# The last expert stage with centred weights, variances from a quadratic form, and rows scaled per expert

### What does this kernel compute?

```python
def _L1_ffn_ref(h, router_w, rn_g, rn_b, w1, ln_g, ln_b, w2, on_g, on_b):
    h_norm = layer_norm(h, rn_g, rn_b)
    g = softmax(einsum('bsd,ed->bse', h_norm, router_w))      # 4 experts
    top2_w, top2_idx = top_k(g, 2)
    top2_w = top2_w / (sum(top2_w, -1) + 1e-8)
    hid = einsum('bsd,edh->bseh', h, w1)                      # 128 -> 256 for each expert
    hid = relu(layer_norm(hid, ln_g, ln_b))                   # over the 256, eps 1e-5
    expert_out = einsum('bseh,ehd->bsed', hid, w2)            # 256 -> 128
    out = sum(take_along_axis(expert_out, top2_idx) * top2_w)
    return layer_norm(out, on_g, on_b)
x = x + _L1_ffn_ref(_layernorm(x), ...)
```

### Which lines change?

The weights of the first product are centred over each expert's 256 columns, which makes the mean of every hidden row zero. The variance is then a quadratic form of the input row: the 128x128 matrix of each expert (`gram`, made from the turned weights) is multiplied with `xnT`, the result with `xnT` again by element, and a product with one column of ones adds over the features. The gain is multiplied into the weights. The factor of each token and expert (routing weight over deviation) is turned and spread over the partitions by products on 32 rows (`f_columns`), and VectorE scales `xnT` by it for each expert, before the hidden product. The hidden product comes out turned; a second product on 32 rows adds the shift times the routing weight. After ReLU the down products of all four experts add up in one bank for each batch. Routing and factors are made for each batch by itself. The preparation of the weights stands in the recurrence stage and in the attention stage that follows it. The order of TensorE and its fillers in those places change too.

```diff
+            def w1_turns():
+                pe.wait_ge(s("fw_act"), 4)
+                for q in range(8):
+                    i = tr(ps[:, q // 4, (q % 4) * P:(q % 4 + 1) * P], w1_sb[:, q * P:(q + 1) * P], ident)
+                    if q % 4 == 3:
+                        i.then_inc(s("fw_ps"), 1)
...
+            def w1_gram():
+                pe.wait_ge(s("fw_act"), 6)
+                for e in range(FE):
+                    for v in range(2):
+                        part = w1T[:, (2 * e + v) * P:(2 * e + v + 1) * P]
+                        i = mm(ps[:, 0, e * P:(e + 1) * P], part, part, start=(v == 0), stop=(v == 1))
+                i.then_inc(s("fw_ps"), 1)
+            def w1_shifts():
+                pe.wait_ge(s("f_pre"), 3)
+                for v in range(2):
+                    i = mm(ps[:, 1, v * P:(v + 1) * P], shift_cols[:, v, :], ident, start=True, stop=True)
+                i.then_inc(s("fw_ps"), 1)
+            def w1_gains():
...
+                pe.wait_ge(s("f_pre"), 1)
+                for q in range(8):
+                    i = mm(ps[:, 2 + q // 4, (q % 4) * P:(q % 4 + 1) * P], ones, gain_diag[:, q * P:(q + 1) * P],
+                           start=True, stop=True)
+                    if q % 4 == 3:
+                        i.then_inc(s("fw_ps"), 1)
             r_mean(1)
+            w1_turns()
             r_output(0)
-            keep_warm(3, 2)
             r_variance(1)
-            keep_warm(14, 2)
+            keep_warm(9, 2)
+            w1_gram()
+            w1_shifts()
             r_spread(1)
+            w1_gains()
             turn_batch(4, 0, 6)
-            keep_warm(3, 2)
+            pe.wait_ge(s("fw_act"), 8)
+            keep_warm(3, 1)
             query(0, 6)
             r_output(1)
-            keep_warm(2, 2)
+            pe.wait_ge(s("fw_act"), 7)
             natural(0, 0)
+            pe.wait_ge(s("fw_act"), 10)
             natural(0, 1)
@@ PE, last stage @@
-            def f_hidden(c):
...
-            def f_turn(b, qs):
...
+            def f_route(b):
+                pe.wait_ge(s("rwgb"), 2)
+                pe.wait_ge(s("xnT"), 2 * 5 + b + 1)
+                for j in range(CB):
+                    mm(ps[:, ROUTE_BANK[b], j * FE:(j + 1) * FE], xnchunk(CB * b + j), rwgb[:, 0:FE], start=True, stop=True)
+                mm(ps[:, ROUTE_BANK[b], CB * FE:(CB + 1) * FE], ones, rwgb[:, FE:2 * FE], start=True,
+                   stop=True).then_inc(s("f_rt_ps"), 1)
+            def f_quad(b, es):
+                pe.wait_ge(s("xnT"), 2 * 5 + b + 1)
+                for e in es:
+                    if b == 0:
+                        pe.wait_ge(s("x_exp"), 24 * 2)
+                    else:
+                        pe.wait_ge(s("f_z"), e + 1)
+                    mm(ps[:, e, :], gram[:, e * P:(e + 1) * P], xnT[:, b, 1:S + 1], start=True, stop=True).then_inc(s("f_y_ps"), 1)
+            def f_variance(b):
+                for e in range(FE):
+                    pe.wait_ge(s("f_z"), FE * b + e + 1)
                     for j in range(CB):
-                        i = tr(ps[:, 4 + r % 2, j * P:(j + 1) * P], hn[CB * b + j][:, q * P:(q + 1) * P], ident)
-                    i.then_inc(s("f_hT_ps"), 1)
-            def f_down(c):
...
+                        i = mm(ps[:, FACTOR_BANK[b], FE * j + e:FE * j + e + 1], quad_form[:, e, j * P:(j + 1) * P],
+                               ones[:, 0:1], start=True, stop=True)
+                i.then_inc(s("f_rt_ps"), 1)
+            def f_factor(b):
+                pe.wait_ge(s("f_c"), b + 1)
+                for j in range(CB):
+                    i = tr(ps[:, FACTOR_BANK[b], j * P:(j + 1) * P], factor[:, b, j, :], ident)
+                i.then_inc(s("f_ct_ps"), 1)
+            def f_columns(b, es):
+                pe.wait_ge(s("f_pre"), 4 + FE)
+                pe.wait_ge(s("f_ct"), b + 1)
+                for e in es:
+                    rows = slice(32 * e, 32 * e + 32)
+                    if b == 0:
+                        bank = e
+                        pe.wait_ge(s("f_z"), FE + e + 1)
+                    else:
+                        bank = (4, 7)[e % 2]
+                        if e >= 2:
+                            pe.wait_ge(s("f_xs"), FE + e - 1)
+                    mm(ps[:, bank, :], first_row[rows, :], factorT[rows, b, :], start=True, stop=True).then_inc(s("f_bc_ps"), 1)
+            def f_hidden(b, v):
+                n = 2 * b + v
                 for e in range(FE):
-                    for v in range(2):
-                        i = mm(ps[:, 4 + c % 2, e * P:(e + 1) * P], hidT[:, 2 * e + v, c * P:(c + 1) * P],
-                               w2_sb[:, (2 * e + v) * P:(2 * e + v + 1) * P], start=(v == 0), stop=(v == 1))
-                i.then_inc(s("f_o_ps"), 1)
-            def f_expert(e):
...
+                    pe.wait_ge(s("f_xs"), FE * b + e + 1)
+                    if n:
+                        pe.wait_ge(s("f_hT"), FE * (n - 1) + e + 1)
+                    q = 2 * e + v
+                    mm(ps[:, e, :], w1_sb[:, q * P:(q + 1) * P], xs[:, b, e, :], start=True, stop=False)
+                for e in range(FE):
+                    rows = slice(32 * e, 32 * e + 32)
+                    mm(ps[:, e, :], shift_rows[rows, v * P:(v + 1) * P], factorT[rows, b, :], start=False,
+                       stop=True).then_inc(s("f_hT_ps"), 1)
+            def f_down(b, v):
+                for e in range(FE):
+                    pe.wait_ge(s("f_hT"), FE * (2 * b + v) + e + 1)
+                    q = 2 * e + v
+                    for j in range(CB):
+                        i = mm(ps[:, DOWN_BANK[b], j * P:(j + 1) * P], hidT[b][:, q, j * P:(j + 1) * P], w2_sb[:, q * P:(q + 1) * P],
+                               start=(v == 0 and e == 0 and j == 0), stop=(v == 1 and e == FE - 1), skip_group_check=True)
+                if v == 1:
+                    i.then_inc(s("f_o_ps"), 1)
             keep_warm(10, 2)
             output_half(1, 0)
             turn_batch(5, 0, 3)
             keep_warm(3, 2)
             pe.wait_ge(s("in_late"), 16 * 2)
-            f_hidden(0)
+            f_quad(0, (0, 1))
             output_half(1, 1)
-            f_hidden(1)
-            f_hidden(2)
-            keep_warm(3, 5)
-            turn_batch(5, 1, 5)
-            keep_warm(3, 4)
-            pe.wait_ge(s("rwgb"), 2)
-            pe.wait_ge(s("xnT"), 2 * 5 + 2)
-            for c in range(NT):
-                mm(ps[:, 4, c * FE:(c + 1) * FE], xnchunk(c), rwgb[:, 0:FE], start=True, stop=True)
-            mm(ps[:, 4, NT * FE:(NT + 1) * FE], ones, rwgb[:, FE:2 * FE], start=True, stop=True).then_inc(s("fl_ps"), 1)
-            keep_warm(4, 5)
-            f_hidden(3)
-            keep_warm(6, 5)
-            f_hidden(4)
-            keep_warm(7, 5)
-            f_turn(0, range(2))
-            f_hidden(5)
-            f_turn(0, range(2, 4))
-            f_hidden(6)
-            f_turn(0, range(4, 8))
-            f_down(0)
-            f_down(1)
-            f_hidden(7)
-            f_down(2)
-            f_down(3)
-            pe.wait_ge(s("f_hn"), F_DONE(6))
-            keep_warm(10, 6)
-            f_turn(1, range(4))
-            f_expert(0)
-            f_turn(1, range(4, 6))
-            f_expert(1)
-            f_turn(1, range(6, 8))
-            f_expert(2)
-            f_expert(3)
+            f_route(0)
+            f_quad(0, (2, 3))
+            f_variance(0)
+            keep_warm(8, 6)
+            turn_batch(5, 1, 4)
+            keep_warm(4, 6)
+            f_quad(1, range(FE))
+            f_route(1)
+            keep_warm(10, 4)
+            f_factor(0)
+            f_variance(1)
+            f_columns(0, range(FE))
+            pe.wait_ge(s("f_ct"), 1)
+            keep_warm(6, 7)
+            pe.wait_ge(s("fw_dve"), 2)
+            f_hidden(0, 0)
+            f_down(0, 0)
+            f_hidden(0, 1)
+            f_factor(1)
+            f_columns(1, (0, 1))
+            f_down(0, 1)
+            f_columns(1, (2, 3))
+            f_hidden(1, 0)
+            f_down(1, 0)
+            f_hidden(1, 1)
+            f_down(1, 1)
@@ ACT @@
+            for e in range(FE):
+                act.wait_ge(s("fw_dve"), 1)
+                part = w1_sb[:, e * FH:(e + 1) * FH]
+                A(part, part, ACT.Identity, bias=wmean[:, e:e + 1]).then_inc(s("fw_act"), 1)
...
+                A(w1T[:, v * S:(v + 1) * S], ps[:, v, :], ACT.Copy).then_inc(s("fw_act"), 1)
...
+            A(gram, ps[:, 0, :], ACT.Copy, scale=1.0 / FH).then_inc(s("fw_act"), 1)
...
+            A(shift_rows, ps[:, 1, 0:FH], ACT.Copy).then_inc(s("fw_act"), 1)
...
+                A(gains[:, v * S:(v + 1) * S], ps[:, 2 + v, :], ACT.Copy).then_inc(s("fw_act"), 1)
...
-            def f_norm(c):
...
-            def f_relu(b, q):
...
-            f_norm(0)
-            f_norm(1)
-            act.wait_ge(s("fsub"), 1)
-            A(fsm[:, :, :], fsm[:, :, :], ACT.Exp).then_inc(s("fexp"), 1)
-            f_norm(2)
-            f_norm(3)
```

(204 more changed lines are left out.)

105 lines of the change are left out of this document (removed).

### What did one profiled run look like?

How to read it: one execution, slowest core, us unless ns; L and a number is a source line. 1 busy time by engine, 2 the same in 40 slices (tenths; PEclk the granted TensorE clock), 3 DMA queues, 4 the chain that set the end, 5 groups by cost and what they waited for, 6 DMA issues and landing times.

```text
span 385.6 us, 5615 instructions
## 1 busy us (share of the span) xinstructions
PE 346.6 (90%) x2112; PEld 203.8 (53%) x2112; DVE 267.1 (69%) x693; ACT 144.6 (37%) x285; POOL 62.8 (16%) x72
## 2 busy tenths in 40 slices
PE   7866886998999999999999989999999999998890
PEld 2645554845664353445458755555535334546690
DVE  3347999797766454877975566887885178867865
ACT  0476771303532456045420234113216520348450
POOL 3400939000013000110000110000130001422401
PEclk9898999659999999999999999999999999799996
DMA  7700000000000000000000030000000000000000
GB/s 266 256 3 0 3 0 2 0 0 0 2 3 27 0 2 3 0 0 0 3 0 2 0 110 2 2 3 2 0 2 0 2 1 2 0 0 3 0 29 27
DMA packets 5070, 7.25 MB, mean 19 GB/s; under 512 B 1331, under 2 KB 3891, under 8 KB 4915
## 3 DMA queue, kind: packets, MB, share of 16 engines
q1 hardware_dynamic: 5043, 6.89, 5.4%
HBM read 6.36 MB, written 0.52 MB: 18 GB/s over the span
## 4 chain that ended last, share of the span: by engine, by line
PE 62%; DVE 24%; issue 6%; ACT 4%; POOL 1%; DMA 1%; POOLq 0%; DVEq 0%; ACTq 0%
DVE Mx L1381 8%; PE ps L582 4%; PE ps L735 4%; PE ps L737 4%; PE ps L760 3%; PE ps L563 3%; PE ps L950 3%; PE ps L828 3%; PE ps L595 3%; PE ps L325 2%; PE ps L599 2%; PE ps L852 2%; DVE st L1326 2%; PE ps L499 2%; DVE mxp L1467 2%
## 5 line engine op out<-in xcount | busy, mean ns | idle before, releaser
L1863 POOL TENSOR_TENSOR rstd<-veps,half 128x4 f32<-128x4 f32 x14 | 14.2, 1014 | 235.3 <-DVE veps L1331 220.9
L325 PE MATMUL ps<-half 128*128 128x512 bf16 x172 | 48.5, 415 | 1.1 <-POOL xnT L1897 1.1
L1381 DVE TENSOR_REDUCE Mx<-ps 128x4 f32<-128x1024 f32 x32 | 36.7, 1213 | 7.6 <-PE ps L430 7.6
L1467 DVE TENSOR_REDUCE mxp<-ps 128x8 f32<-128x616 f32 x32 | 24.6, 796 | 13.5 <-PE ps L563 13.5
L325 PEld LDWEIGHTS ps<-half 128*128 128x128 bf16 x172 | 18.3, 112 | 25.3 <-issue 13.5
L1039 ACT ACTIVATE xnT<-ps 128x512 f32<-128x512 f32 x10 | 6.0, 598 | 60.7 <-PE ps L331 60.7
L430 PE MATMUL ps<-bd,Qp 128*128 128x512 f32 x64 | 22.9, 457 | 6.4 <-ACT Qp L1079 3.3
L563 PE MATMUL ps<-Kbd,Qh_f 32*128 32x308 f32 x128 | 22.1, 456 | 0.8 <-DVE mxp L1467 0.6
L582 PE MATMUL ps<-Qh_f,Kbd 32*103 32x512 f32 x96 | 22.3, 624 | 0.3
L1685 DVE TENSOR_TENSOR big<-ps,Wtab 128x512 f32<-128x512 f32 x32 | 19.8, 680 | 1.2 <-PE ps L828 1.2
L1188 ACT ACTIVATE aux<-ps 103x512 f32<-103x512 f32 x32 | 16.8, 599 | 9.1 <-PE ps L583 9.1
(11 more groups left out here) (335 smaller groups left out, 724.5 us busy)
## 6 DMA issues: line engine op xcount, KB each, us to landing
wm_sb<-wm_dram SPq DMA_DIRECT2D x1, 1728.0 KB, 7.7
wm_sb<-w_dram SPq DMA_DIRECT2D x2, 512.0 KB, 4.1
cst<-consts_dram SPq DMA_DIRECT2D x1, 640.0 KB, 3.9
x_tm<-x_dram SPq DMA_DIRECT2D x2, 256.0 KB, 4.0
rowsb<-rows_dram SPq DMA_DIRECT2D x1, 512.0 KB, 5.7
wb_sb<-wb_dram SPq DMA_DIRECT2D x1, 512.0 KB
out_dram<-aux SPq DMA_DIRECT2D x2, 256.0 KB, 2.3
wr_sb<-wr_dram SPq DMA_DIRECT2D x1, 320.0 KB, 6.8
```

The lines of the kernel that those rows point to most:

```text
L325: mm(ps[:, bank, 0:cols], const16[:, 0:P], const16[:, 0:cols], start=True, stop=True)
L1381: V.tensor_reduce(Mx[:, j, b, 4 * g:4 * g + 4], ps[:, pair:pair + 2, :].rearrange("p v (h n) -> p (v h) n", n=NS), AXX, ALU.max).then_inc( ...
L1467: V.tensor_reduce(mxp[:, b, j, 64 * u:64 * u + 64:HD].rearrange("p (v h) -> p v h", v=2), ps[:, bank:bank + 2, 0:4 * NC].rearrange("p v (h ...
```

### How fast was the old version?

| quantity | before |
|---|---|
| median of 3 runs (lowest, highest) | 386.12 us (385.22, 391.24) |
| the profiled execution, its time | 387.42 us |
| the profiled execution, its span | 385.6 us |
| its mean granted clock of TensorE | 0.953 |
| busy PE / DVE / ACT / POOL | 346.6 / 267.1 / 144.6 / 62.8 us |
| chain that ended last: PE / DVE / issue / ACT | 62% / 24% / 6% / 4% |
| ACT L1294, 128x512 out of a bank, with ReLU | x16, 774 ns each |
| POOL L1863, 128x4 to a power | x14, 1014 ns each |

### What happened to the run time?

The edit cost 4.9% of the run time.

| | before | changed |
|---|---|---|
| median (lowest to highest) | 386.17 us (385.22 to 391.24) | 404.29 us (404.03 to 406.55) |
| profiled execution: its time, its span | 387.42, 385.6 us | 406.55, 404.7 us |
| its mean granted clock of TensorE | 0.953 | 0.941 |

The changed kernel is slower: the ratio of its runs to those of before is 1.0486, with a 95% interval of 1.0441 to 1.0531. Some executions fall into a slower state, among them 391.24 us of the kernel before and 401.80 of one experiment; ratios, intervals and the row of that experiment leave them out.

The account below looks back on a forecast made before the run. TensorE was taken to bound the last stage: 58.8 us of work and fillers from 321.98, 2 of waits, a 7.9 tail and 1.5 of preparation gave about 392.2 us of span; predicted 392.5 us, range 386 to 399.

Parts of the forecast that it names:

- TensorE bounds the stage: Last stage: from 321.98 to just before 376.55 mostly matmuls and filler, so the sum is TensorE's own work.
- The tail behind the last down product: End of the kernel: the last weighted sum (1.12 us) leaves the tail, which goes from 9.05 to 7.9 us.
- The prices of single products: TensorE, last stage: 0.20 us for few moving columns under a 128-column weight, 1.07 for four products on 32 rows.
- The column sums: Last stage, TensorE: 32 column sums for the variances added, 6.4 us.
- The shift products with the waits for the rectified rows: Last stage: sixteen shift products in four sets, 4.3 us; down groups wait for their first rectified row, 2 in all.
- The spread factors: Last stage, TensorE: spreading the factors adds 2.1 us; their turns, another 0.9, are counted separately.
- The preparation: Ahead, at the recurrence's end: 8 transposes and 18 small products (5.2 us) for 10 fillers (2.2), 1.5 counted.
- The fillers: Last stage, TensorE: 28 fillers at 0.22 us each bring about 52.7 us of work to 58.8.
- the rival way to come out not slower: Waits shorter than the 28 fillers, full clock throughout, column sums at half cost, preparation hidden: about 385 us.
- VectorE's serial route to the factors: Last stage: waited for before the first scaled product, it pushes towards slower; no size given.

### Why was the prediction wrong?

The main cause of the measured loss is two groups of small products on TensorE's unbroken row: 32 column sums with one moving column, with the falls of the granted clock that come with them, and 16 shift products on 32 rows, with the waits for ScalarE behind them. With 30 of the column sums and all of the shift products left out the kernel takes 387.04 us against 386.46 of the kernel before beside it, a ratio of 0.9998; with them it takes 404.29. The rest of the change balances: without those products the last stage, from its first product to the end of its last down product, is 51.77 us long against 54.46 before, and the preparation of the weights ahead of it takes 2.2 back.

Right was that TensorE bounds the stage, and that the kernel gets slower, though the largest chance, 0.50, stood on a change within 2%. TensorE is busy for 67.0 of the 70.75 us of the changed stage, and 13 us less busy time of VectorE and 11 less of ScalarE did not make the kernel faster. The tail behind the last down product came out as forecast (7.9 for 8.15 measured). The prices of single products were right too: four column sums took 0.79 us where the clock was full, 0.20 each as forecast, and a set of four shift products 1.11 for 1.07. The Trainium skill says in "TensorEngine Tiling (Array Packing)", section Performance Considerations, that a product with one moving column takes as long as one with sixty; the traces agree as far as they go, with 0.20 us for one, four and sixteen columns alike (0.79, 0.79 and 0.80 for four products).

Wrong was the time, 392.5 us with 386 to 399 as its range. For the stage the sum had 60.8 us, 58.8 of products and fillers and 2 of waits; the profiled execution of the changed kernel took 70.75. The step that failed is that TensorE's work was added up at full clock, each product at its own length. Term by term:

- The column sums were put at 6.4 us. Leaving 30 of the 32 out lowered the median by 10.6 us. What they cost beyond their own length is the clock: in the profiled execution of the changed kernel the granted clock fell from 1.00 to 0.50 within each of the two rows of sums, with TensorE shown as busy, and stayed there for some 7 us, over fillers, spreads and the first hidden products. With 24 fillers moved from behind the sums to between them, and not one product fewer, the clock stayed at 1.00 in both rows, and the kernel took 400.53 us (3.8 less, 5.9 by the ratios to the kernel before). How much the clock costs differs between executions. The stretch from the first product of the stage to the first hidden product took 31.07 us in that execution, but 28.93 and 29.23 in two others with the same sums and fillers, one without the shift products and one without the preparation; with the moved fillers it took 24.78, with few sums 19.96. So the sums cost 9 to 11 us there, of which 4 to 6 come back by the order alone. The Trainium skill ties the two levels to how busy TensorE was ("TensorE: Matmul & The Clock Gate", Part 1); in this trace PE stood at busy 1.00 ahead of both falls, so its busy share alone did not foretell them.
- The clock had warned. The stretches of the kernel before show one such fall, during its nine routing products of four moving columns (start and end, length, busy time with records of PE, PEld, DVE, ACT and POOL, then the granted clock, DMA share, GB/s):

```profile
331.00:332.00 1.00, 1.00 (x11) 1.00 (x10) 0.95 (x7) 0.30 (x1) 0.00 (x0) 0.99 0.00 0
332.00:333.00 1.00, 1.00 (x7) 1.00 (x6) 0.93 (x6) 1.00 (x3) 0.32 (x1) 0.50 0.00 0
...
338.00:339.00 1.00, 1.00 (x4) 0.19 (x2) 0.09 (x1) 1.00 (x3) 0.00 (x0) 0.60 0.00 0
```

  That the routing products bring this fall about was not tested. The change cut them in two groups, and put two longer rows of smaller products behind them. With 30 of the column sums left out and both routing groups in place, the clock stayed at 1.00 through the stage.
- The shift products with the waits for the rectified rows were put at 6.3 us (4.3 and 2). Leaving the shift products out brought 7.0. The mechanism was right, the size a little short.
- The spread factors were put at 2.1 us, two sets of four products side by side. They took 4.26: the first set ran at half clock (2.02), and the second is issued as two pairs, each of which takes as long as a full set (1.13 and 1.11).
- The preparation was put at 1.5 us; the stretch of the recurrence and attention stage that holds it is 2.2 us shorter without it.
- The fillers were put at 6.1 us, and the rival way to come out not slower rested on waits shorter than the fillers that stand in them; but a filler that is issued runs in any case. They took about 8.9, since many ran at half clock. Without them the kernel took 400.47 us, 3.8 less (6.3 by the ratios to the kernel before), with useful products at half clock for 20 us instead of 14.
- VectorE's serial route to the factors, named as a push the other way, did not set the end: when the column sums ahead of the factors were left out, their time came back but for about 1.1 us more idle time of TensorE (1.7 us up to the first hidden product, 0.6 before).

Two things are open. In one execution of the kernel with the moved fillers the clock fell later, behind a wait of 1.1 us and two spreads, where the same order did not bring it down in the changed kernel. And the kernel without the preparation took 396.84 us, 7.5 below the changed kernel, where its trace accounts for 2.2; what more it gained goes with a higher mean clock in its quicker runs (0.969 and 0.978 against 0.954 in the profiled one), and no trace shows why.

### What carries over to other kernels?

Where TensorE's row is unbroken, a rewriting that moves statistics from VectorE to TensorE has to be paid product by product, and products with one moving column or 32 rows cost far more time than their arithmetic suggests: here 0.20 us for one column against 0.24 for 128, and 1.11 us for four products on 32 rows against 0.86 for one on 128 rows. Before adding a row of them, look in the profile before for a stretch in which the granted clock fell while TensorE was busy, and try the sum also with the products behind it at half clock. Fillers that were needed anyway did more here among such products (400.53 us) than behind them (404.29). And look at more than one execution before taking a cost of the clock from it: the same stretch of products was about 2 us longer in one execution than in two others.

### What did the runs show that was not expected?

- The clock fell while the profile showed TensorE busy: busy 1.00 and clock 0.50 stood side by side. In the four profiled executions with unbroken rows of one-column products the fall came 1.3 to 4.6 us after the first of them, twice only behind the row, and lasted 3.4 to 10.2 us.
- Two 32-row products side by side take as long as four: 1.13 us for two, 1.11 for four.
- On GpSimd a power of 16 columns took 2.90 us where one of 4 columns took 1.01; it was hidden here.
